# Attention scores of two heads at once, from unstacked 64-row operands instead of stacked 128-row copies

## The diff under test

The scores of both heads of a pair are computed at the even step, straight from `qk_sp`: for each tile of 128 queries three terms, and for each term one product with partitions 0 to 63 (head 0) and one with partitions 64 to 127 (head 1), written to different PSUM banks. The stacked copies, their DMAs and semaphores go; a small tensor of zeros takes over what else read zeros from them (the clearing of `sorted_rows`). The scores now wait for VectorE's pass over both heads of the pair before, and the semaphore of the scores counts pairs.

```diff
-            def scores(g):
-                pair, a = divmod(g, 2)
-                plain, stacked = qk_sp[qk_buf(pair)], qk_st[pair % 2]
-                stacked_here(pe, pair, a)
-                if g >= 2:
-                    pe.wait_ge(s_max, g - 1)
+            def scores(pair):
+                plain = qk_sp[qk_buf(pair)]
+                pe.wait_ge(s_pjfree, number[("q", pair)] + 1)
+                if pair:
+                    pe.wait_ge(s_max, 2 * pair)
                 for t in range(NT):
                     at = slice(t * P, (t + 1) * P)
-                    pe.matmul(pS[g % 2][:, t, :], stacked[:, a, Q_HI, at], stacked[:, a, K_HI, :], start=True, stop=False)
-                    last = pe.matmul(pS[g % 2][:, t, :], plain[:, Q_HI, at], stacked[:, a, K_LO, :], start=False, stop=True)
+                    for n, (q_part, k_part) in enumerate(((Q_HI, K_HI), (Q_HI, K_LO), (Q_LO, K_HI))):
+                        for a in range(2):
+                            last = pe.matmul(pS[a][:, t, :], plain[half(a), q_part, at], plain[half(a), k_part, :],
+                                             start=n == 0, stop=n == 2)
                 last.then_inc(s_S, 1)
...
             for g in steps:
-                if 0 <= g < G:
-                    scores(g)
+                if 0 <= g < G and g % 2 == 0:
+                    scores(g // 2)
...
                     if n >= QK_RING:
-                        act.wait_ge(s_S, 2 * (n - QK_RING + 1))
+                        act.wait_ge(s_S, n - QK_RING + 1)
...
-                    dve.wait_ge(s_S, g + 1)
+                    dve.wait_ge(s_S, g // 2 + 1)
...
-            def stack(pair):
-                src, to = qk_sp[qk_buf(pair)], qk_st[pair % 2]
-                sp.wait_ge(s_pjfree, number[("q", pair)] + 1)
-                if pair == 0:
-                    sp.wait_ge(s_qkz, 4)
-                for a in range(2):
-                    if pair >= 2:
-                        sp.wait_ge(s_S, 2 * (pair - 2) + a + 1)
-                    sp.dma_start(f32(to[half(a), a, :, :]), f32(src[half(a), K_HI:Q_LO, :])).then_inc(s_qkst[pair % 2][a], DMA)
-                    sp.dma_start(f32(to[half(1 - a), a, 0:2, :]), f32(src[half(a), K_HI:Q_LO + 1:Q_LO, :])).then_inc(
-                        s_qkst[pair % 2][a], DMA)
```

More of the change, by code:

```diff
@@ L543, in emit_attention @@
         qk_sp = [sb(f"qk_sp{i}", [P, 4, S], F32R) for i in range(QK_RING)]
-        qk_st = [sb(f"qk_st{i}", [P, 2, 3, S], F32R) for i in range(2)]
-        s_qkst = [[sem(f"s_qkst{i}_{a}") for a in range(2)] for i in range(2)]
-        s_qkz = sem("s_qkz")
+        zeros = sb("zeros", [DH, D])
+        s_zeros = sem("s_zeros")
         E = [sb(f"E{i}", [P, NT, S]) for i in range(E_RING)]
@@ L663, in half @@
             return slice(a * DH, (a + 1) * DH)
-        def stacked_here(eng, pair, a):
-            eng.wait_ge(s_qkst[pair % 2][a], 2 * DMA * (pair // 2 + 1))
         shared.finished = [(s_pj, len(number)), (shared.s_warm, 1), (router.s_weight, SETS - 1), (s_attlo, G // 2)]
@@ L722, in clear_sorted @@
                 if s == n == 0:
-                    sp.wait_ge(s_qkz, 4)
+                    sp.wait_ge(s_zeros, 1)
                 if s >= 2 and n == units_filled(s) - shared.clears_of(s):
@@ L726, in clear_sorted @@
                 to = shared.sorted_rows[group_of(s)].rearrange("(c p r) d -> c p r d", p=DH, r=CLEAR_ROWS // DH)
-                zeros = f32(qk_st[0][half(1), 0, K_LO, :])
-                sp.dma_start(to[n], zeros.unsqueeze(1).broadcast_to([DH, CLEAR_ROWS // DH, D])).then_inc(shared.s_zero[s % 2], DMA)
+                sp.dma_start(to[n], zeros[:, :].unsqueeze(1).broadcast_to([DH, CLEAR_ROWS // DH, D])).then_inc(shared.s_zero[s % 2], DMA)
             def store_normed(b):
@@ L748, in _ @@
                 load_weights(i)
-            for pair in range(QK_LEAD):
-                stack(pair)
             sp.wait_ge(s_wlo, ways.index(x_in.tile(1)) + 1)
@@ L762, in _ @@
                 for what in uses.get(g, ()):
[L763 to L766, removed]
+                    if what[0] == "q" and 0 <= what[1] - FIRST_CLEAR < len(clear_after):
+                        sp.wait_ge(s_pjfree, number[what] + 1)
+                        clear_sorted(*clear_after[what[1] - FIRST_CLEAR])
                 if LATER_STEPS <= g < LATER_STEPS + 2:
@@ L801, in _ @@
             pool.wait_ge(s_const, 1)
[L802 to L805, removed]
+            pool.memset(zeros[:, :], 0.0).then_inc(s_zeros, 1)
+            pool.wait_ge(s_zeros, 1)
             pool.memset(shared.ones[:, :], 1.0).then_inc(s_ones, 1)
```

## The program it belongs to

```python
qh = proj_heads(layernorm(x), Wq)          # (32, 16, 256, 64)
kh = proj_heads(ctx, Wk)
vh = proj_heads(ctx, Wv)
scores = jnp.einsum('bhqd,bhkd->bhqk', qh, kh) + attn_mask    # 256 x 256 for each of 512 heads
probs = jax.nn.softmax(scores, axis=-1)
att = jnp.einsum('bhqk,bhkd->bhqd', probs, vh)
x = x + att.transpose(0, 2, 1, 3).reshape(b, s, -1) @ Wo.T
x = x + experts(layernorm(x))
```

## Where the time went without the edit

| | |
|---|---|
| median time | 2108.86 us |
| the profiled execution's own time | 2111.69 us |
| its span | 2109.9 us |
| TensorE products busy | 2015.4 us (96%) |
| TensorE weight loads busy | 1950.4 us (92%) |
| VectorE | 1857.4 us (88%) |
| ScalarE | 1673.3 us (79%) |
| GpSimd | 1526.3 us (72%) |
| mean granted TensorE clock | 0.99 |
| share of the chain that ended last | TensorE 54%, VectorE 18%, GpSimd 17% |

### One profiled run, no edit

The page is one execution under the profiler, slowest core; times in us unless marked ns, Lnnn a source line. Parts: engine busy times, 40 slices in busy tenths (PEclk is TensorE's granted clock), DMA queues, the critical chain, the costliest instruction groups (busy, mean ns, idle before and its releaser), DMA issues.

```text
span 2109.9 us, 57683 instructions
## 1 busy us (share of the span) xinstructions
PE 2015.4 (96%) x16164; PEld 1950.4 (92%) x16164; DVE 1857.4 (88%) x6148; ACT 1673.3 (79%) x4763; POOL 1526.3 (72%) x2552
## 2 busy tenths in 40 slices
PE   7999999999999999999999999999988999999994
PEld 6999999999999999999999999998977999999994
DVE  7999999989898999999998989898988678877766
ACT  6988898888888888888888888888876665566662
POOL 4555678887878787888888787878764666655536
PEclk9999999999999999999999999999999999999997
DMA  7777777778777777765566656565566899988876
GB/s 206 193 179 183 191 208 211 208 195 213 205 209 201 208 206 212 204 179 157 160 164 165 166 164 164 158 163 158 158 187 226 293 321 308 311 284 282 293 244 205
DMA packets 252736, 439.99 MB, mean 209 GB/s; under 512 B 35600, under 2 KB 145680, under 8 KB 252432
## 3 DMA queue, kind: packets, MB, share of 16 engines
q1 hardware_dynamic: 227856, 369.17, 62.1%
q0 software_dynamic: 24576, 67.14, 9.8%
HBM read 133.40 MB, written 135.00 MB: 127 GB/s over the span
## 4 chain that ended last, share of the span: by engine, by line
PE 54%; DVE 18%; POOL 17%; issue 6%; DMA 2%; ACT 2%; SPq 1%; POOLq 0%; DVEq 0%; ACTq 0%
PE pj L115 6%; PE pj L117 6%; PE pj L116 6%; POOL E L878 5%; PE pT L990 5%; PE pV L1003 5%; DVE E L1231 4%; PE epG L115 4%; PE epG L117 4%; PE epG L116 4%; PE epT L1743 3%; DVE PT_lo L1250 3%; POOL sorted_rows L857 3%; PE pS L979 2%; PE pS L980 2%
## 5 line engine op out<-in xcount | busy, mean ns | idle before, releaser
L878 POOL TENSOR_SCALAR E<-E,rinv 128x256 f32<-128x256 f32 x1024 | 481.4, 481 | 274.1 <-DVE rinv L1206 267.2
L1071 ACT ACTIVATE E<-E,negmax 128x256 f32<-128x256 f32 x1024 | 508.7, 502 | 1.6 <-DVE negmax L1231 1.6
L1231 DVE CUSTOM_DVE_ANT_0 E<-pS,m_in 128x256 f32<-128x256 f32 x1024 | 386.4, 414 | 18.5 <-PE pS L980 17.3
L1250 DVE TENSOR_TENSOR PT_lo<-pT,PT_hi 128x512 fp32r<-128x512 f32 x512 | 350.1, 684 | 21.7 <-ACT PT_hi L1089 18.1
L1706 POOL DMA_INDIRECT block<-expert_rows,slot x256 | 245.3, 958 | 169.4 <-PE epY L117 125.2
L1089 ACT ACTIVATE PT_hi<-pT 128x512 fp32r<-128x512 f32 x512 | 304.7, 595 | 12.9 <-PE pT L990 5.3
L990 PE MATMUL pT<-ident,E 128*128 128x128 f32 x2048 | 308.6, 273 | 4.6 <-POOL E L878 3.4
L1003 PE MATMUL pV<-PT_hi,V 128*128 128x256 f32 x1024 | 285.5, 301 | 7.2 <-DVE PT_lo L1250 7.1
L979 PE MATMUL pS<-qk_st 128*128 128x256 f32 x1024 | 271.2, 287 | 12.5 <-DMA qk_st<-qk_sp 12.2
L980 PE MATMUL pS<-qk_st,qk_sp 128*128 128x256 f32 x1024 | 267.2, 282 | 0.0
L1003 PE MATMUL pV<-PT_lo,V 128*128 128x256 f32 x1024 | 266.0, 282 | 0.0
(11 more groups left out here) (318 smaller groups left out, 6791.9 us busy)
## 6 DMA issues: line engine op xcount, KB each, us to landing
qk_st<-qk_sp SPq DMA_DIRECT2D x512, 192.0 KB
qk_st<-qk_sp SPq DMA_DIRECT2D x512, 128.0 KB
sorted_rows<-qk_st SPq DMA_DIRECT2D x144, 256.0 KB
xg<-sorted_rows SPq DMA_DIRECT2D x72, 512.0 KB
expert_rows<-block SPq DMA_DIRECT2D x72, 512.0 KB
x_in<-in_x SPq DMA_DIRECT2D x32, 256.0 KB, 3.2
c_in<-in_ctxT SPq DMA_DIRECT2D x32, 256.0 KB, 3.8
m_in<-in_mask SPq DMA_DIRECT2D x32, 256.0 KB, 3.7
```

The costliest lines, as they stand in the source:

```text
L878: last = pool.tensor_scalar(e[:, t, :], e[:, t, :], rinv[:, r, t:t + 1], 1.0, ALU.mult, ALU.mult)
L1071: last = act.activation(E[r][:, t, :], E[r][:, t, :], ACT.Exp, bias=negmax[:, r, t:t + 1], scale=-1.0, accum_out=rowsum[:, r, t:t + 1])
L1231: last = dve.tensor_tensor_reduce(out=E[r][:, t, :], in0=pS[g % 2][:, t, :], in1=m_in.tile(b)[:, t, :], scale=-1.0, scalar=BIG, op0=ALU.ad ...
L1250: dve.tensor_tensor(lo[:, :, :], pT[n % 2][:, :, :], f32(hi[:, :, :]), ALU.subtract).then_inc(s_ptlo, 1)
```

## Forecast, written ahead of the run

The prediction took TensorE to bound the attention stage: 0.48 us more a pair, 123 us for 256 pairs, less 20 to 30 us from vanished waits and idle time, gave 2203 us, 8 times in 10 between 2065 and 2238.

## Measured

Run time went up by 1.5%.

The changed kernel takes 2140.07 us (median of 8 runs, 2139.19 to 2142.02) against 2108.36 us for the kernel before, run beside it: 1.0151 times, 95% interval 1.014 to 1.0162, 31.7 us slower. The direction was forecast, the size was not: 94 us were expected.

A forecast was written before the change was run, and what follows sets the result against it.

The forecast's parts named there:

- TensorE sets the pace: Attention stage, 800 to 1100 us: TensorE busy 293.10 of 300 us, against 278.88 for VectorE and 249.09 for GpSimd.
- A 64-row product costs as much as a 128-row one, 0.12 us: Scores of a pair: 12 products at 0.12 us take 1.44 us against 0.96 for 8, 0.48 us more.
- serial weight loads: Score products: each pays for its own load of 128 stationary columns, one after the other, no shorter with half the rows.
- middle case: Scores: products overlap but loads are serial, or the array drains at each switch; 2110 to 2170 us.
- vanishing waits and idle time: TensorE: waits that vanish with the copies, and some of its idle time, give back 20 to 30 us.
- more work for TensorE, less what the copies give back: Attention scores: 123 us more TensorE work for 256 pairs; copies had cost TensorE only 12.5 us of waiting.

## Afterwards

### Why the forecast had the direction right and the size wrong

**The main cause.** The changed kernel is slower mainly because both heads of a pair are now computed in one go, which costs 26.9 us. The change does three things. It removes the stacked copies; it moves both heads of a pair to the even step, where the scores wait for VectorE's pass over both heads of the pair before; and it turns 8 products of 128 rows into 12 of 64 rows. Three kernels separate them. With 8 products of 128 rows from the unstacked tensor, head by head, the kernel took 2101.6 us, 7.1 us less than with the copies (these products leave out a term and add up both heads, so the scores are wrong, but what follows the last score product takes 548 to 551 us in every one of these kernels). With the same products for both heads in one go it took 2128.5 us, 26.9 us more. With the 12 products of 64 rows in turn it took 2140.1 us, another 11.5 us. So the largest part of the loss is the scores of two heads in one go: -7.1 + 26.9 + 11.5 = 31.3 us (31.7 by the medians of the two kernels timed beside each other).

The traces show the wait behind it: 0.4 us of idle TensorE ahead of the score products head by head, 27.9 us in one go, 26.9 of them until VectorE had finished its pass; in the changed kernel 28.3, in 53 of 256 pairs. Two PSUM buffers used to let TensorE work on one head while VectorE still read the other; now both must be free at once. From start to start, between 200 and 1400 us, the first score product comes on average 261 ns after the product before it in one go and 116 head by head. That is 37 us for 256 pairs, of which shorter waits elsewhere give part back, so the agreement of 26.9 us of waiting with 26.9 us of time is partly chance.

That one go costs 26.9 us is shown by the two kernels that differ in nothing else. That it does so through this wait is read from their traces: no kernel was run that does both heads in one go and waits for one head's buffer only. The 64-row products were tried in turn only with both heads in one go, so their 11.5 us hold for that order.

**"TensorE sets the pace" held only in part.** It is busy 98% of the attention stage before and after. But VectorE is busy 93%, and the two wait for each other within a step. Four 64-row products fewer took 61 us off TensorE and 31 us off the time. Putting the scores after the key projection gave VectorE 0.7 us more and cut TensorE's wait from 28.3 to 2.3 us, but the kernel became 31 us slower: VectorE then stood idle 105.6 us until the scores came.

**"A 64-row product costs as much as a 128-row one, 0.12 us" is the step that failed.** The forecast took 1.44 us for 12 of them; from the first to the next group they take 0.91 us. They run two by two, one in each half of the array, 3 to 9 ns apart, at about 0.118 us for two. With the same 12 not taken in turn the visit takes 1.25 us and the kernel 2218.0 us. The forecast read serial weight loads out of the transposes, which take 0.11 us with half the columns; the changed kernel starts twelve loads 54 ns apart on average, so loads of the two halves do not follow each other at that price. The trace of the kernel before also spoke against a load that adds to its product. In its time line full-row products of 256 columns start 0.12 us apart, and those of 512, with a load of the same size, 0.23:

```profile
803.07 0.28 PE L116 MATMUL pj<-xnT_lo,wq_hi 128*128 128x256 f32 x1
803.18 0.28 PE L117 MATMUL pj<-xnT_hi,wq_lo 128*128 128x256 f32 x1
...
804.33 0.39 PE L116 MATMUL pj<-wv_lo,cT_hi 128*128 128x512 f32 x1
804.56 0.39 PE L117 MATMUL pj<-wv_hi,cT_lo 128*128 128x512 f32 x1
```

Here the moving columns set the pace. The transposes work on plain float32 and not on the split type, so their 0.11 us need not be the load; no run tells the two apart. The Trainium skill, "TensorE: Matmul & The Clock Gate", section LDWEIGHTS, says that a load takes columns / 1.2 ns whatever its rows; one after the other these twelve would take 1.28 us by an estimate from that page. The whole visit is shorter, 0.91 us.

**The price of going over to 64 rows was left out of the forecast's sum.** It stood only in a middle case beside it (overlapping products with serial loads or with a drain at each switch) at 2110 to 2170 us. The products alone would have saved 0.25 us a pair (6 x 0.118 against 8 x 0.12). But the first product enters 89 ns late, the second two come 105 ns late, the next full-row product 88 and the one after it 105 ns late: 0.39 us a visit. Altogether TensorE spends 0.145 us more on a pair, 37 us in all, where the forecast had 123. Two visits for a pair instead of one cost 110 us, 0.43 us a pair. The start distances show 0.34 of it; the rest is not traced step by step, but in that kernel VectorE also waits 197.3 us for the scores, against 0.2 in the changed kernel. The Trainium skill, "TensorEngine Tiling (Array Packing)", Key Properties, says that tiles load and multiply in parallel and that a change of tiling mode drains the engine. The trace agrees with both: 3 to 9 ns between the products of the two halves, and these late starts.

**Of TensorE's 37 us only 11.5 reached the end.** Some of the added work falls where TensorE waited anyway: its idle time between 200 and 1400 us was 33.5 us with full rows in one go and is 22.9 us with 64 rows. The mean visit of a pair, waits included, grew only from 1354 to 1457 ns, 26 us for 256 pairs: the first product came 65 ns later on average and not 89, which fits a late entry that a wait for VectorE hides. And the waits before the projections for VectorE's subtraction and GpSimd's low part fell from 12.9 to 0.4 us in that stretch.

**The wait for both heads was put at nothing.** The forecast let vanishing waits and idle time give back 20 to 30 us. Taking the copies away gave 7.1 us, and some 25 of TensorE's 37 us did not reach the end; but the change also brought in a wait of 28 us for VectorE, and one go cost 26.9 us. The text before the forecast says that the scores now wait for both heads; the sum gave that no price.

**What was luck.** The price of a 64-row product was far too high and the wait for both heads was missing; these errors have opposite signs, which is why the range (2065 to 2238 us) still held the time. The direction owes much to luck too. The cause that the forecast named, more work for TensorE, less what the copies give back, is worth 11.5 - 7.1 = 4.4 us if these differences add; the 26.9 us that make the kernel clearly slower were not in the sum. The middle case of 2110 to 2170 us held the time and was right about overlap and a price at each switch, but it had no wait for VectorE either.

### What to carry to other kernels

Two 64-row products, one in each half of the array and issued in turn, cost what one full-row product does (0.118 us for the two). By the start distances each passage from full rows to half rows and back cost 0.34 to 0.39 us here: weigh it against what the visit saves (six such pairs of products in place of eight full-row ones saved 0.25 us and did not pay for it), and make the visits few and long. Where two buffers let an engine and its reader work past each other, filling both in one go gives that up: ask of such a change first which wait now needs two things done, and look at how far behind the reader runs. Dropping 168 MB of DMA traffic was worth 7 us of 2108, no more than the 12.2 us that TensorE had waited for it.

### What was not expected of the hardware

Half-row products of the same half, one after the other, are not as dear as full-row ones either: with all six of one half first and then all six of the other, the twelve take 1.25 us, 0.104 each, a late second start included. These are the distances from start to start in that kernel, medians in ns: first from the product before to the first of the twelve, then between them, last those of the two products that follow:

```
209 | 222 119 7 110 112 5 111 6 113 117 119 | 205 224
```

Two of the three short distances (7 and 6 ns) lie between products of one half; no run tells why. The second start after a change of rows is late as well as the first: with the halves in turn the second two products come 219 ns after the first two, here the second product 222 ns after the first, and on the way out it is 223 or 224 ns.
